# Front of a selective-scan layer: the next chunk's input is turned and split ahead of the last two narrow products

## The chip, the cores and the metric

The kernel runs on one core of a Trainium2 chip. The metric is the device time of one execution, in microseconds (us). TensorE (PE) multiplies matrices and transposes, VectorE (DVE) and ScalarE (ACT) do elementwise work, GpSimd (POOL) helps, and the queue of SyncE (SP) starts DMA transfers. Every engine runs its own program in its own order; they meet by semaphores only.

## The reference, cut to what matters

Four layers follow one another, each with a residual and a layer norm: attention, a feed-forward layer with ternary weights, a selective-scan (state-space) layer, and a mixture of experts. The change touches only the part of the third layer that stands ahead of its scan, called the front here:

```python
xz = jnp.einsum('ed,bld->bel', in_proj_w, hidden_states)      # 512 -> 2048 channels
x, z = jnp.split(xz, 2, axis=1)
x_conv = conv_b + sum(conv_w[:, k] * x_pad[:, :, k:k + l] for k in range(4))
x = silu(x_conv)
x_dbl = jnp.einsum('ed,bdl->bel', x_proj_w, x)                # 1024 -> 128 + 16 + 16
dt_low, Bm, Cm = jnp.split(x_dbl, [128, 144], axis=1)
dt = jnp.einsum('dr,brl->bdl', dt_proj_w, dt_low)
delta = jax.nn.softplus(dt + dt_proj_b)                       # x, silu(z), delta, B, C go to the scan
```

All is float32. `hidden_states` is 4 x 1024 x 512.

## The kernel before, in words

The kernel is one program of seven phases one behind another: attention, feed-forward, front, scan, routing, experts, final norm. The engines meet at a barrier between phases. The front (`front_body`) cuts the 4 x 1024 tokens into eight chunks of 512 tokens: B = 4 sequences b, HALVES = 2 halves h of each. Chunk number c = 2b + h, so c runs from 0 to 7. Within a chunk t runs over KC = 8 tiles of 128 channels.

A chunk does this:

- **Turn and split.** PE transposes the chunk's input `x_tok` (L1288): four slots of four 128x128 transposes, k = 0 to 3, 16 in all. ACT copies each slot to `xh`, rounded to the matmul's faster float type (L1202), and DVE subtracts to get the rest, `xl` (L1380). ACT hands the four slots back once `xl` is there (L1204, L1205).
- **Project.** For each tile t PE makes x and z as 12 matmuls each, high times high, high times low, low times high (L1253). ACT copies x out to `pre` (L1146 to L1151) and writes silu(z) to `sz` (L1155). DVE makes the convolution of four taps (L1341, L1344), ACT its silu, `xs` (`silu_x`, L1163).
- **Narrow.** For each tile PE multiplies `xs` into `low_acc` (`narrow`, L1267) and after every fourth tile four small products into `bc_acc` (L1271). In the code narrow(t - 2) stands behind the projection of tile t, so narrow(6) and narrow(7) are left for the chunk's end. When both are done PE signals `dbl_done`, and ACT copies the two sums to `dt_low` and `bc_parts` (L1228, L1229).
- **The step sizes come later.** While chunk c is projected, PE makes the step-size products of chunk c - 1 tile by tile (`step_size`, L1259) from `dt_low`; ACT adds the bias (L1172) and DVE takes the magnitude (L1368, L1370). The softplus of chunk c - 2 starts at the head of chunk c: ACT loads a table and does eight exponentials (L1184), loads another and does eight logarithms (L1191), and only then copies out the first x. DVE then combines them tile by tile (`pick`, L1352 to L1363) with help from POOL. ACT may overwrite a tile's `lin` (L1172) only after DVE's last step (L1363) on that tile.

What sets the order is the code's order on each engine and one ring of RING = 4 PSUM banks (`ring`). Transposes, x, z and step sizes take the ring's slots in turn, 4 + 3 x 8 = 28 uses per chunk. A use may start when the use four places before it was handed back by ACT (`ring_free`). The first slot of the next chunk's transposes therefore needs the step size of t = 6 handed back, the second and third x and z of t = 7, the fourth the step size of t = 7. Before the projections of a chunk start, PE waits until all four transposed slots were handed back (`ring_free` at `use(b, h, KD) + RING`).

PE, ACT and DVE write chunks 0 and 1 out (`turn(0, first=True)`) and run the other three pairs in a loop of three passes. SP writes the last pair out as well. The input of a chunk is loaded by SP two chunks ahead (L1062), as soon as the buffer's last transposes are done.

Of the kernel before, what the change touches and what calls it, by code (L numbers as in the profile page):

```python
# [4 lines left out]
F32 = mybir.dt.float32  # L5
# [949 lines left out]
def front_body(nc, x2, conv_w, conv_b, xpT, dpT, dp_b, xs_d, sz_d, dt_d, bc_d, shared):  # L955
# [11 lines left out]
    with ExitStack() as ctx:  # L967
# [58 lines left out]
        def chunk_no(b, h):  # L1026
            return b * HALVES + h

        def use(b, h, u):
            return chunk_no(b, h) * USES + u  # L1030

        def exists(first, h, lag):

            return not first or h >= lag
# [92 lines left out]
        def _(act):  # L1127
# [65 lines left out]
            def turn(b, first=False):  # L1193
                for h in range(HALVES):
                    c0 = chunk_no(b, h)
                    lag = exists(first, h, 1)
                    if first and h == 0:
                        split_weights(0)
                        split_weights(1)
                    for k in range(KD):  # L1200
                        act.wait_ge(ring_full, use(b, h, TURN + k) + 1)
                        act.activation(xh[:, k], ring[k % RING][:], ACT.Copy).then_inc(xh_done, 1)  # L1202
                    for k in range(KD):
                        act.wait_ge(xl_done, c0 * KD + k + 1)  # L1204
                        act.sem_inc(ring_free, 1)  # L1205
                    if first and h == 0:
                        for i in range(2, len(COLS)):
                            split_weights(i)
                        act.wait_ge(loaded, 16 * 5)
                        act.wait_ge(wl_done, len(COLS))  # L1210
                    if exists(first, h, 2):
                        exps(c0 - 2)
                        logs(c0 - 2)
                    for t in range(KC):
                        project_out(b, h, t)
                        if lag:
                            step_size((c0 - 1) * KC + t, t, ring[(DT + 3 * t) % RING], use(b, h, DT + 3 * t) + 1)
                        else:

                            act.wait_ge(ring_free, use(b, h, DT + 3 * t) + RING)  # L1220
                            act.sem_inc(ring_free, 1)
                        if t:
                            silu_x(b, h, t - 1)
                        if t == 1 and lag:
                            take_bc(*back(b, h, 1))
                    silu_x(b, h, KC - 1)
                    act.wait_ge(dbl_done, c0 + 1)
                    act.activation(dt_low[:], low_acc[:], ACT.Copy).then_inc(dbl_free, 1)  # L1228
                    act.activation(bc_parts[:], bc_acc[:], ACT.Copy).then_inc(dbl_free, 1)  # L1229

            turn(0, first=True)
            with act.Fori(1, B) as b:
                turn(b)
            c = B * HALVES - 1
            for t in range(KC):
                step_size(c * KC + t, t, ring[t % RING], (c + 1) * USES + t + 1, last=True)
# [6 lines left out]
        @block.tensor  # L1243
        def _(pe):
            pe.wait_ge(const_made, 4 + OUT)
            pe.sem_inc(narrowed, OUT)

            def project(b, h, t):
                for u, col in ((X + 3 * t, t * P), (Z + 3 * t, DI + t * P)):
                    pe.wait_ge(ring_free, use(b, h, u) + 1)  # L1250
                    for k in range(KD):
                        for w, part in ((wh, xh), (wh, xl), (wl, xh)):
                            last = pe.matmul(ring[u % RING][:], w[:, k, col:col + P], part[:, k], start=k == 0 and w is wh and part is xh,  # L1253
                                             stop=k == KD - 1 and w is wl)
                    last.then_inc(ring_full, 1)

            def step_size(t, bank, used):
                pe.wait_ge(ring_free, used)
                pe.matmul(bank[:], w_dt[:, t * P:(t + 1) * P], dt_low[:], start=True, stop=True).then_inc(ring_full, 1)  # L1259

            def narrow(b, h, t):
                if t == 0:

                    pe.wait_ge(loaded, 16 * 5)
                    pe.wait_ge(dbl_free, 2 * chunk_no(b, h) + 2)
                pe.wait_ge(xs_done, chunk_no(b, h) * KC + t + 1)
                pe.matmul(low_acc[:], w_x[:, t, 0:DT_RANK], xs[:, t % OUT], start=t == 0, stop=t == KC - 1)  # L1267
                if t % OUT == OUT - 1:

                    for g in range(OUT):  # L1270
                        last = pe.matmul(bc_acc[g * 2 * N_ST:(g + 1) * 2 * N_ST, :], w_x[:, t - OUT + 1 + g, DT_RANK:], xs[:, g],  # L1271
                                         start=t < OUT, stop=t == KC - 1)
                    last.then_inc(narrowed, OUT)

            def add_parts(b, h):

                pe.wait_ge(dbl_free, 2 * chunk_no(b, h) + 4)
                pe.wait_ge(bc_copied, chunk_no(b, h) + 1)
                pe.matmul(bc_sum[:], adder[:], bc_parts[:], start=True, stop=True).then_inc(bc_summed, 1)

            def turn(b, first=False):
                for h in range(HALVES):
                    c0 = chunk_no(b, h)
                    pe.wait_ge(x_loaded[h], 16 * (b + 1))
                    for k in range(KD):
                        pe.wait_ge(ring_free, use(b, h, TURN + k) + 1)
                        for t in range(CT):
                            last = pe.transpose(ring[k % RING][:, t * P:(t + 1) * P], x_tok[:, h, t, k * P:(k + 1) * P], ident[:])  # L1288
                        last.then_inc(ring_full, 1)
                    if first and h == 0:  # L1290
                        pe.wait_ge(wl_done, 2)

                    pe.wait_ge(ring_free, use(b, h, KD) + RING)
                    for t in range(KC):
                        if first and h == 0 and t == BANK // P:

                            pe.wait_ge(wl_done, len(COLS))
                        project(b, h, t)
                        if exists(first, h, 1):
                            if t == 0:  # L1300

                                pe.wait_ge(dbl_free, 2 * c0 + 1)
                            step_size(t, ring[(DT + 3 * t) % RING], use(b, h, DT + 3 * t) + 1)
                            if t == 0:
                                add_parts(*back(b, h, 1))
                        else:
                            pe.wait_ge(ring_full, use(b, h, DT + 3 * t))
                            pe.sem_inc(ring_full, 1)
                        if t >= 2:
                            narrow(b, h, t - 2)  # L1310
                    narrow(b, h, KC - 2)
                    narrow(b, h, KC - 1)
                    pe.wait_ge(narrowed, (c0 + 1) * KC + OUT)
                    pe.sem_inc(dbl_done, 1)

            turn(0, first=True)
            with pe.Fori(1, B) as b:
                turn(b)
            pe.wait_ge(dbl_free, 2 * B * HALVES + 1)
            add_parts(B - 1, HALVES - 1)  # L1320
            for t in range(KC):
                step_size(t, ring[t % RING], B * HALVES * USES + t + 1)

        @block.vector
        def _(dve):
# [46 lines left out]
            def turn(b, first=False):  # L1372
                for h in range(HALVES):
                    c0 = chunk_no(b, h)
                    if first and h == 0:
                        split_weights(0)
                        split_weights(1)
                    for k in range(KD):
                        dve.wait_ge(xh_done, c0 * KD + k + 1)
                        dve.tensor_tensor(xl[:, k], ring[k % RING][:], xh[:, k].bitcast(F32), ALU.subtract).then_inc(xl_done, 1)  # L1380
                    if first and h == 0:
# [11 lines left out]
            with dve.Fori(1, B) as b:  # L1393
                turn(b)
            n0 = B * HALVES * KC
            for t in range(KC):

# [1075 lines left out]
```

## Time and profile before

| what | value |
|---|---|
| time, median of 3 runs | 4599.97 us (4595.36 to 4608.78) |
| the profiled execution's own time | 4609.02 us |
| its span in the trace | 4607.5 us |
| busy over the whole span | PE 84%, DVE 62%, POOL 51%, ACT 49% |
| the front in the trace | from about 1917 us to 2593 us |

The profiled execution is 9.05 us above the median of the three runs, and 1.5 us of it lie outside the span. Starts below are microseconds from the span's start. A PE row of a float32 matmul counts two records where the program has one, so x2 is one narrow product, x16 with 128x128 is one chunk's transposes, and the four small products into `bc_acc` are x8.

### The profile page before, as it was taken

How to read it: one execution, taken by the hardware profiler on the slowest of the kernel's cores; microseconds unless marked ns; L12 is line 12 of the kernel's file. 1: busy time of each engine (PE TensorE's matmuls, PEld its weight loads, DVE VectorE, ACT ScalarE, POOL GpSimd, SP SyncE). 2: the span in 40 equal slices, each digit the busy share in tenths (PEclk: the TensorE clock that was granted, in tenths of full speed). 3: DMA queues.
4: the chain of work that ended last, by engine and by line, in shares of the span. 5: the costliest groups of instructions: out<-in, count | busy, mean ns of one | idle time of the engine just before them, and what ended most of it. 6: DMA issues, size and time to landing. Idle time of an engine off the chain costs nothing. (4 is left out here: it accounts for less than half of the span.)

```text
span 4607.5 us, 58764 instructions
## 1 busy us (share of the span) xinstructions
PE 3882.9 (84%) x20711; PEld 2558.0 (56%) x20711; DVE 2841.8 (62%) x4125; ACT 2274.0 (49%) x4063; POOL 2358.1 (51%) x1129
## 2 busy tenths in 40 slices
PE   8999999999859999799897299999999996993661
PEld 4444444444437777666564277777777775781220
DVE  2553554544442222348786799999999996683115
ACT  1342433423422222244545399999999996331110
POOL 4762663634402222102222699999999996421220
PEclk8999999999879999899998599999999998996885
DMA  3122221231230110222221413221222112557997
GB/s 119 51 52 64 74 63 47 57 92 28 83 112 19 36 36 19 72 76 104 97 90 72 165 38 110 74 100 48 85 99 81 67 37 93 196 182 238 294 282 236
DMA packets 185152, 447.99 MB, mean 97 GB/s; under 512 B 18160, under 2 KB 19824, under 8 KB 183888
## 3 DMA queue, kind: packets, MB, share of 16 engines
q1 hardware_dynamic: 162432, 376.33, 24.5%
q0 software_dynamic: 18256, 60.19, 4.7%
q10 hardware_dynamic: 4224, 8.39, 0.5%
q8 instruction: 136, 2.23, 0.2%
q14 instruction: 104, 0.85, 0.1%
HBM read 266.31 MB, written 127.94 MB: 86 GB/s over the span
## 5 line engine op out<-in xcount | busy, mean ns | idle before, releaser
L1541 POOL TENSOR_TENSOR sc_hb<-sc_w,sc_b_all 128x2048 f32<-128x2048 f32 x256 | 1157.0, 4553 | 33.0 <-PE sc_turn L1613 17.5
L1575 ACT ACTIVATE sc_decay<-sc_dt,sc_a_neg 128x512 f32<-128x512 f32 x1024 | 819.4, 800 | 36.5 <-DVE sc_hb L1680 32.4
L1565 ACT ACTIVATE sc_h_T<-sc_turn,sc_c_col 128x512 f32<-128x512 f32 x1024 | 810.4, 791 | 2.5 <-PE sc_turn L1613 2.1
L1613 PE MATMUL sc_turn<-sc_ident,sc_hb 128*128 128x128 f32 x4096 | 659.0, 284 | 118.3 <-ACT sc_h_T L1565 54.7
L1613 PEld LDWEIGHTS sc_turn<-sc_ident,sc_hb 128*128 128x128 f32 x4096 | 441.2, 141 | 346.4 <-ACT sc_h_T L1565 222.7
L1680 DVE TENSOR_TENSOR_SCAN sc_hb<-sc_decay,sc_hb 128x512 f32<-128x512 f32 x512 | 602.8, 1217 | 11.8 <-POOL sc_hb L1541 4.9
L1680 DVE TENSOR_TENSOR_SCAN sc_hb<-sc_decay,sc_state,sc_hb 128x512 f32<-128x512 f32 x512 | 609.4, 1264 | 0.4 <-issue 0.3
L1619 PE MATMUL sc_y_acc<-sc_ident,sc_h_T 128*128 128x128 f32 x4096 | 598.6, 273 | 0.0
L318 POOL TENSOR_TENSOR at_probs<-at_probs 128x1536 f32<-128x1536 f32 (+1 forms) x96 | 297.3, 3097 | 472.2 <-PE at_o_acc L497 362.6
L401 ACT ACTIVATE at_probs<-at_sc_T 128x512 f32<-128x512 f32 (+3 forms) x768 | 328.9, 501 | 349.6 <-PE at_l_acc L507 230.6
L1619 PEld LDWEIGHTS sc_y_acc<-sc_ident,sc_h_T 128*128 128x128 f32 x4096 | 478.2, 141 | 0.1
L748 POOL TENSOR_TENSOR ff_hl<-ff_hid,ff_hh 128x512 fp32r<-128x512 f32 x88 | 113.4, 1289 | 467.1 <-ACT ff_hh L781 467.1
L593 DVE TENSOR_REDUCE at_max_col<-at_misc 128x1 f32<-128x128 f32 (+3 forms) x256 | 116.1, 486 | 329.2 <-PE at_misc L459 327.8
L593 DVE TENSOR_REDUCE at_part_max<-at_misc 128x1 f32<-128x512 f32 (+3 forms) x512 | 268.3, 583 | 78.0 <-PE at_misc L456 43.3
L486 PE MATMUL at_sc_T<-at_q_st,at_k_st 97*128 97x512 f32 (+3 forms) x768 | 298.0, 434 | 19.6 <-ACT at_probs L401 13.7
L1112 POOL TENSOR_SCALAR fr_series<-shared 128x512 f32<-128x512 f32 x56 | 55.7, 994 | 499.1 <-ACT shared L1184 307.1
L904 DVE TENSOR_TENSOR ff_hid<-ff_up,ff_gate 128x512 f32<-128x512 f32 x88 | 60.8, 691 | 391.1 <-ACT ff_gate L776 391.1
L456 PE MATMUL at_misc<-at_k_st,at_q_st 96*128 96x512 f32 (+3 forms) x768 | 284.0, 429 | 6.2 <-DVE at_part_max L593 3.8
L436 PE MATMUL at_misc<-shared 128*128 128x512 f32 x512 | 232.6, 609 | 14.8 <-DMA shared<-in_xT 14.8
L1253 PE MATMUL fr_ring<-fr_xh,fr_wh 128*128 128x512 f32 x512 | 224.5, 438 | 19.8 <-ACTq L1205 16.4
L486 PEld LDWEIGHTS at_sc_T<-at_q_st,at_k_st 97*128 97x128 f32 x768 | 154.2, 203 | 136.6 <-ACT at_probs L401 102.0
L1253 PE MATMUL fr_ring<-fr_xl,fr_wh 128*128 128x512 f32 x512 | 205.4, 401 | 0.0
(262 smaller groups left out, 6878.6 us busy)
## 6 DMA issues: line engine op xcount, KB each, us to landing
ex_w<-in_w SPq DMA_DIRECT2D x32, 1536.0 KB, 10.6
sc_b_all<-bc_d SPq DMA_DIRECT2D x32, 1024.0 KB, 12.0
ex_w<-in_w SPq DMA_DIRECT2D x32, 768.0 KB, 14.1
at_q_st<-at_high SPq DMA_DIRECT2D x128, 128.0 KB, 3.2
sz_d<-fr_sz SPq DMA_DIRECT2D x64, 256.0 KB, 2.0
xs_d<-fr_xs SPq DMA_DIRECT2D x64, 256.0 KB, 2.0
dt_d<-shared SPq DMA_DIRECT2D x64, 256.0 KB, 2.1
sc_dt<-dt_d SPq DMA_DIRECT2D x16, 1024.0 KB, 5.1
```

The costliest lines, as they stand in the source:

```text
L318: pool.tensor_tensor(first, first, second, ALU.add).then_inc(pair_added, 1)
L401: act.activation(probs[:, r % PROBS, h, q0:], sc_T[score_of(b, i, s, h) % SC][:, q0:], ACT.Exp, scale=SCALE)\
L456: last = pe.matmul(bank[:, 0:nk], q_st[0:STACK, j % 2, h, qt * P:(qt + 1) * P], k_st[0:STACK, j % 2, h, k0:k0 + nk], start=True, stop=not ...
L486: last = pe.matmul(sc_T[score_of(b, i, s, h) % SC][:, q0:], k_st[:, g % 2, h, kt * P:(kt + 1) * P], q_st[:, g % 2, h, qb * BANK + q0:(qb + ...
L593: dve.tensor_reduce(dst, misc[bank_of(b, v)][:, 0:nk], AX, ALU.max).then_inc(misc_free[bank_of(b, v)], 1)
L1253: last = pe.matmul(ring[u % RING][:], w[:, k, col:col + P], part[:, k], start=k == 0 and w is wh and part is xh, stop=k == KD - 1 and w is wl)
L1541: pool.tensor_tensor(hb[:, n % STATE_SLOTS], w[:, i % 2], b_all[:, i // 2, n].unsqueeze(1).broadcast_to([P, GROUP, CHUNK]), ALU.mult)\
L1565: act.activation(h_T[:, (n * BLOCKS + k) % TURN_SLOTS], turn_b[k % 2][:], ACT.Copy, scale=c_col[:, i // 2, k, n:n + 1]).then_inc(h_T_done, 1)
L1575: act.activation(decay[c % 2][:], dt[:, i % 2, c], ACT.Exp, scale=a_neg[:, i % 2 * GROUP + c, n:n + 1]).then_inc(decay_done, 1)
L1613: last = pe.transpose(turn_b[k % 2][:, c], hb[:, n % STATE_SLOTS, c, k * P:(k + 1) * P], ident[:])
L1619: last = pe.matmul(y_acc[c][:, k * P:(k + 1) * P], h_T[:, (n * BLOCKS + k) % TURN_SLOTS, c], ident[:], start=False, stop=n == N_ST - 1 and ...
L1680: dve.tensor_tensor_scan(hb[:, n % STATE_SLOTS, c], decay[c % 2][:], hb[:, n % STATE_SLOTS, c], state[:, i % 2 * GROUP + c, n:n + 1] if i ...
```

## The change

The transposes of a chunk, their copies to `xh` and the subtractions to `xl` are moved to the end of the chunk before. On PE they stand between narrow(5) and narrow(6). On ACT the four copies stand between the silu of tile 6 and the silu of tile 7, and the hand-back of the four slots behind the silu of tile 7. On DVE the four subtractions stand behind the last tile's magnitude. Chunk 0 keeps them at its head, and chunk 7 has none to do at its end. Because the last chunk differs, the last pair of chunks is written out on PE, ACT and DVE, and their loop makes two passes.

```diff
+        def following(b, h):
+            return (b, h + 1) if h + 1 < HALVES else (b + 1, 0)
...
+            def high(b, h):
+                for k in range(KD):
+                    act.wait_ge(ring_full, use(b, h, TURN + k) + 1)
+                    act.activation(xh[:, k], ring[k % RING][:], ACT.Copy).then_inc(xh_done, 1)
+
+            def free_turned(b, h):
+                for k in range(KD):
+                    act.wait_ge(xl_done, chunk_no(b, h) * KD + k + 1)
+                    act.sem_inc(ring_free, 1)
...
+                    if more:
+                        high(*following(b, h))
                     silu_x(b, h, KC - 1)
+                    if more:
+                        free_turned(*following(b, h))
                     act.wait_ge(dbl_done, c0 + 1)
                     act.activation(dt_low[:], low_acc[:], ACT.Copy).then_inc(dbl_free, 1)
                     act.activation(bc_parts[:], bc_acc[:], ACT.Copy).then_inc(dbl_free, 1)
...
             turn(0, first=True)
-            with act.Fori(1, B) as b:
+            with act.Fori(1, B - 1) as b:
                 turn(b)
+            turn(B - 1, last=True)
...
+            def turn_x(b, h):
+                pe.wait_ge(x_loaded[h], 16 * (b + 1))
+                for k in range(KD):
+                    pe.wait_ge(ring_free, use(b, h, TURN + k) + 1)
+                    for t in range(CT):
+                        done = pe.transpose(ring[k % RING][:, t * P:(t + 1) * P], x_tok[:, h, t, k * P:(k + 1) * P], ident[:])
+                    done.then_inc(ring_full, 1)
...
+                    if not (last and h == HALVES - 1):
+                        turn_x(*following(b, h))
                     narrow(b, h, KC - 2)
                     narrow(b, h, KC - 1)
                     pe.wait_ge(narrowed, (c0 + 1) * KC + OUT)
                     pe.sem_inc(dbl_done, 1)
...
+            def low(b, h):
+                for k in range(KD):
+                    dve.wait_ge(xh_done, chunk_no(b, h) * KD + k + 1)
+                    dve.tensor_tensor(xl[:, k], ring[k % RING][:], xh[:, k].bitcast(F32), ALU.subtract).then_inc(xl_done, 1)
...
                         convolve(b, h, t)
                         if exists(first, h, 1):
                             magnitude((c0 - 1) * KC + t, t)
+                    if not (last and h == HALVES - 1):
+                        low(*following(b, h))
```

ScalarE at the end of a looped chunk, from the silu of tile 6 to the exponentials of the next chunk, before (`fr_xs` is the silu, `fr_xh` the high part of the next chunk's input, REGISTER_ALU and ISA rows compute or carry waits):

```order
L1163 ACTIVATE fr_xs<-fr_conv 128x512
L1159 REGISTER_ALU
L1163 ACTIVATE fr_xs<-fr_conv 128x512
L1227 REGISTER_ALU
L1228 ACTIVATE fr_dt_low<-fr_low_acc 128x512
L1229 ACTIVATE fr_bc_parts<-fr_bc_acc 128x512
...
L1202 ACTIVATE fr_xh<-fr_ring 128x512
L1204 ISA
L1204 REGISTER_ALU x3
L1184 ACT_TABLE_LOAD
L1184 ACTIVATE shared<-shared 128x512 x8
```

The same place now:

```order
L1167 ACTIVATE fr_xs<-fr_conv 128x512
L1199 ISA
L1200 ACTIVATE fr_xh<-fr_ring 128x512
...
L1200 ACTIVATE fr_xh<-fr_ring 128x512
L1163 REGISTER_ALU
L1167 ACTIVATE fr_xs<-fr_conv 128x512
L1204 ISA
L1204 REGISTER_ALU x3
L1242 ACTIVATE fr_dt_low<-fr_low_acc 128x512
L1243 ACTIVATE fr_bc_parts<-fr_bc_acc 128x512
L1188 ACT_TABLE_LOAD
```

The four copies to `xh` moved from between `bc_parts` and the table load to between the two silus. The wait for `xl` (L1204) moved with them, ahead of `dt_low`.

TensorE at the end of chunk 1, in front of the loop, before (`fr_low_acc` is narrow, `fr_bc_acc` the small products, `fr_x_tok` the transposes):

```order
L1259 MATMUL fr_ring<-fr_dt_low,fr_w_dt 128x512
L1267 MATMUL fr_low_acc<-fr_xs,fr_w_x 128x512 x3
L1271 MATMUL fr_bc_acc<-fr_xs,fr_w_x 32x512 x4
L1317 UNCONDITIONAL_BRANCH
L1317 ISA
L1286 ISA
L1288 MATMUL fr_ring<-fr_ident,fr_x_tok 128x128 x4
```

The same place now:

```order
L1274 MATMUL fr_ring<-fr_dt_low,fr_w_dt 128x512
L1282 MATMUL fr_low_acc<-fr_xs,fr_w_x 128x512
L1301 MATMUL fr_ring<-fr_ident,fr_x_tok 128x128 x16
L1282 MATMUL fr_low_acc<-fr_xs,fr_w_x 128x512 x2
L1286 MATMUL fr_bc_acc<-fr_xs,fr_w_x 32x512 x4
L1337 UNCONDITIONAL_BRANCH
```

All 16 transposes moved from behind the loop's branch to between the first and the second of the three narrow products; behind the small products PE now goes straight to the projections.

## Rows read from the trace of the kernel before

**Rows 1.** Waits of the front: who <- for whom: us, times, longest.
```profile
ACT shared L1172 <- DVE shared L1363: 158.8, 39, 5.1
```

**Rows 2.** Waits of DVE alone, 2073 to 2129 us (chunk 2).
```profile
DVE fr_conv L1341 <- ACT fr_pre L1151: 2.5, 1, 2.5
```

**Rows 3.** Timeline, chunk 2 to 3: start, us, engine, line, work, [idle <-releaser].
```profile
2121.69 1.02 PE L1267 MATMUL fr_low_acc<-fr_xs,fr_w_x 128*128 128x512 f32 x2
...
2124.90 0.69 ACT L1172 ACTIVATE shared<-fr_ring,fr_db 128x512 f32<-128x512 f32 x1 [3.27 <-DVE shared L1363]
...
2125.85 0.63 ACT L1163 ACTIVATE fr_xs<-fr_conv 128x512 f32<-128x512 f32 x1 [0.26 <-ACT shared L1172]
...
2126.53 1.66 PE L1267 MATMUL fr_low_acc<-fr_xs,fr_w_x 128*128 128x512 f32 x2 [3.82 <-ACT fr_xs L1163]
...
2127.72 0.63 ACT L1163 ACTIVATE fr_xs<-fr_conv 128x512 f32<-128x512 f32 x1 [1.25 <-DVE fr_conv L1344]
2128.32 0.43 DVE L1370 TENSOR_SCALAR shared<-shared 128x512 f32<-128x512 f32 x1
...
2128.41 2.08 PE L1267 MATMUL fr_low_acc<-fr_xs,fr_w_x 128*128 128x512 f32 x2 [0.22 <-ACT fr_xs L1163]
2130.41 1.06 PE L1271 MATMUL fr_bc_acc<-fr_xs,fr_w_x 128*32 128x512 f32 x8
2131.63 0.60 ACT L1228 ACTIVATE fr_dt_low<-fr_low_acc 128x512 f32<-128x512 f32 x1 [3.28 <-PEq L1314]
2131.80 1.96 PE L1288 MATMUL fr_ring<-fr_ident,fr_x_tok 128*128 128x128 f32 x16 [0.32 <-PE fr_bc_acc L1271]
2132.13 0.59 ACT L1229 ACTIVATE fr_bc_parts<-fr_bc_acc 128x512 f32<-128x512 f32 x1
2132.61 2.08 ACT L1202 ACTIVATE fr_xh<-fr_ring 128x512 fp32r<-128x512 f32 x4
2133.24 2.48 DVE L1380 TENSOR_TENSOR fr_xl<-fr_ring,fr_xh 128x512 fp32r<-128x512 f32 x4 [4.49 <-ACT fr_xh L1202]
2135.83 1.28 ACT L1184 ACT_TABLE_LOAD   x1 [1.15 <-DVE fr_xl L1380]
2135.90 0.50 PE L1253 MATMUL fr_ring<-fr_xh,fr_wh 128*128 128x512 f32 x1 [2.15 <-ACTq L1205]
```

**Rows 4.** Timeline, the head of chunk 3.
```profile
2143.14 1.02 PE L1259 MATMUL fr_ring<-fr_dt_low,fr_w_dt 128*128 128x512 f32 x2
2145.07 0.51 PE L1253 MATMUL fr_ring<-fr_xh,fr_wh 128*128 128x512 f32 x1
2146.99 0.57 ACT L1151 ACTIVATE fr_pre<-fr_ring 128x512 f32<-128x512 f32 x1
...
2150.77 0.59 PE L1259 MATMUL fr_ring<-fr_dt_low,fr_w_dt 128*128 128x512 f32 x1
```

**Rows 5.** Timeline, chunk 3 to 4 (the loop's branch lies between).
```profile
2206.72 0.59 ACT L1229 ACTIVATE fr_bc_parts<-fr_bc_acc 128x512 f32<-128x512 f32 x1
...
2207.57 2.06 ACT L1202 ACTIVATE fr_xh<-fr_ring 128x512 fp32r<-128x512 f32 x4 [0.26 <-PE fr_ring L1288]
...
2210.88 1.28 ACT L1184 ACT_TABLE_LOAD   x1 [1.24 <-DVE fr_xl L1380]
```

**Rows 6.** Timeline, chunk 1 to 2 (the loop is entered between).
```profile
2054.20 1.98 PE L1267 MATMUL fr_low_acc<-fr_xs,fr_w_x 128*128 128x512 f32 x4 [0.74 <-ACT fr_xs L1163]
...
2057.34 0.60 ACT L1228 ACTIVATE fr_dt_low<-fr_low_acc 128x512 f32<-128x512 f32 x1 [2.67 <-PEq L1314]
...
2061.71 1.28 ACT L1184 ACT_TABLE_LOAD   x1 [1.24 <-DVE fr_xl L1380]
```

**Rows 7.** Timeline of PE, chunk 0 to 1.
```profile
1985.12 1.98 PE L1267 MATMUL fr_low_acc<-fr_xs,fr_w_x 128*128 128x512 f32 x4 [0.26 <-ACT fr_xs L1163]
...
1992.44 0.50 PE L1253 MATMUL fr_ring<-fr_xh,fr_wh 128*128 128x512 f32 x1 [2.08 <-ACTq L1205]
...
1999.69 1.02 PE L1259 MATMUL fr_ring<-fr_dt_low,fr_w_dt 128*128 128x512 f32 x2
```

More of the change, by code:

```diff
@@ L1191, in logs, with turn @@
                     act.activation(dt[:, t], e_t, ACT.Ln, bias=1.0).then_inc(log_done, 1)
-            def turn(b, first=False):
+            def high(b, h):
[6 more added lines that the diff above has]
+                    act.sem_inc(ring_free, 1)
+            def turn(b, first=False, last=False):
                 for h in range(HALVES):
@@ L1196, in turn @@
                     lag = exists(first, h, 1)
+                    more = not (last and h == HALVES - 1)
                     if first and h == 0:
@@ L1199, in turn @@
                         split_weights(1)
[L1200 to L1206, printed above, removed]
+                        high(b, h)
+                        free_turned(b, h)
                         for i in range(2, len(COLS)):
@@ L1279, in add_parts, with turn @@
                 pe.matmul(bc_sum[:], adder[:], bc_parts[:], start=True, stop=True).then_inc(bc_summed, 1)
-            def turn(b, first=False):
+            def turn_x(b, h):
[5 more added lines that the diff above has]
+                    done.then_inc(ring_full, 1)
+            def turn(b, first=False, last=False):
                 for h in range(HALVES):
                     c0 = chunk_no(b, h)
[L1284 to L1289, printed above, removed]
                     if first and h == 0:
+                        turn_x(b, h)
                         pe.wait_ge(wl_done, 2)
@@ L1316, in _ @@
             turn(0, first=True)
-            with pe.Fori(1, B) as b:
+            with pe.Fori(1, B - 1) as b:
                 turn(b)
+            turn(B - 1, last=True)
             pe.wait_ge(dbl_free, 2 * B * HALVES + 1)
@@ L1370, in magnitude, with turn @@
                 dve.tensor_scalar(lin_t, lin_t, 0.0, None, ALU.max).then_inc(relu_done, 1)
-            def turn(b, first=False):
+            def low(b, h):
+                for k in range(KD):
+                    dve.wait_ge(xh_done, chunk_no(b, h) * KD + k + 1)
+                    dve.tensor_tensor(xl[:, k], ring[k % RING][:], xh[:, k].bitcast(F32), ALU.subtract).then_inc(xl_done, 1)
+            def turn(b, first=False, last=False):
                 for h in range(HALVES):
@@ L1377, in turn @@
                         split_weights(1)
[L1378 to L1381, printed above, removed]
+                        low(b, h)
                         for i in range(2, len(COLS)):
@@ L1390, in turn @@
                             magnitude((c0 - 1) * KC + t, t)
+                    if not (last and h == HALVES - 1):
+                        low(*following(b, h))
             turn(0, first=True)
-            with dve.Fori(1, B) as b:
+            with dve.Fori(1, B - 1) as b:
                 turn(b)
+            turn(B - 1, last=True)
             n0 = B * HALVES * KC
```

## The prediction, on record before the changed kernel ran

> **What bounds the kernel now.** The views were read from the outside in: the waits of the whole front, the waits of one engine inside a chunk, then the timeline of each passage from a chunk to the next, which I call boundary 1 (chunk 0 to 1) to boundary 7.
>
> The waits show ACT standing 158.8 us before its step-size copy until DVE's last softplus step is through [rows 1]. So DVE, not PE, sets the pace where the softplus runs (chunks 2 to 7). Inside chunk 2, DVE waits for ACT only once, 2.5 us before the first convolution, and from there never again for another engine [rows 2]; chunks 3 to 7 read the same. A chunk's length is therefore DVE's unbroken block plus what lies from DVE's last convolution to the first one of the next chunk. Only that second part can be changed here.
>
> That part is a chain [rows 3]: last convolution, silu of tile 7 (2127.72), narrow(7) (2128.41), small products (2130.41), `dt_low` (2131.63), `bc_parts` (2132.13), four `xh` copies (2132.61), `xl` (2133.24 to 2135.72), table load (2135.83). Then come exponentials, logarithms, first x copy (2146.99) [rows 4] and DVE's first convolution. PE starts projecting at 2135.90, but that is not what DVE waits for: ACT takes x of tile 0 at 2146.99, when PE has already begun tile 1 (2145.07) [rows 4]. What counts at boundaries 2 to 7 is how early ACT reaches the table load. Chunks 0 and 1 have no softplus; there PE sets the pace, and at boundary 1 the start of PE's projection counts.
>
> **The change, part by part.** *Boundary 3, what goes:* today `bc_parts` is followed by `xh` at 2132.61 and by the table load at 2135.83. With `xh` and `xl` gone from between, the load can stand at 2132.61: 3.22 us [rows 3].
>
> *What comes in:* four `xh` copies now stand between the two silus. ACT's copies follow each other at .50 (2131.63 to 2132.13) [rows 3]. The silu of tile 6 starts at 2125.85, so five steps later, at 2128.35, tile 7's silu starts, against 2127.72: 0.63 us later. Narrow(7) and all behind it shift by as much. Net 3.22 - 0.63 = 2.59.
>
> *Are the transposes there in time?* PE stands idle for 3.82 us after narrow(5) [rows 3]. The first three slots are free by then; 12 transposes take three quarters of 1.96, 1.5 us. The fourth slot is handed back when ACT's L1172 ends, 2125.59; its four transposes take 0.5 and end near 2126.2, before narrow(6) at 2126.53 and before the fourth copy at 2127.85. Queued behind them on PE are narrow(6) and (7), on ACT the silu of tile 7; only the 0.63 results. DVE's `xl` starts when its last magnitude ends, 2128.75, and lasts 2.48, to 2131.23; ACT's hand-back then precedes `dt_low`, which stands at 2131.63 + 0.63 = 2132.26. It hides with 1 us to spare. SP's load of the input comes earlier with the hand-back and has two chunks of time.
>
> *The other boundaries.* 5 and 7 read like 3. At 4 and 6 the loop branches: from `bc_parts` (2206.72) to `xh` it takes 0.85 where 0.48 is usual [rows 3, 5], so I charge ACT's table load the whole 0.37, a bound, since a wait on PE lies in it too. Stretch removed: 2210.88 - 2207.57 = 3.31; silu delayed 0.70 by the same step; net 2.6. Five boundaries: 13.0 us.
>
> *Boundary 2.* No stall of DVE precedes it, so PE is free at 2054.20 - 0.74 = 2053.46 [rows 6]. The transposes run to 2055.4; the fourth copy starts at 2055.6, tile 7's silu at 2056.1; narrow(7) at 2056.8 takes half of 1.98 and the small products 1.06 [rows 3, 6]. `dt_low` follows at 2059.0, against 2057.34, the table load 1.1 later, at 2060.1, against 2061.71: 1.6 us.
>
> *Boundary 1.* PE is free at 1985.12 - 0.26 = 1984.86 [rows 7]. Transposes to 1986.8, tile 7's silu 1987.5 to 1988.1, narrow(7) to 1989.2, small products to 1990.25, then the projection, against 1992.44: 2.2 us. The projection's first 24 products last 7.25 there (to 1999.69) [rows 7]; at the head of chunk 3 also 7.24, but 5.70 one tile on [rows 4]. The 7.2 is a stretch at 1.2 GHz behind an idle of 2.1 us; at full clock it is 5.7. Here that idle shrinks to 0.4, so I count 1.55 more: 3.7.
>
> *Sum:* 13.0 + 1.6 + 3.7 = 18.3 us. The end of chunk 7, the scan and all behind it only move forward. From the profiled execution, 4609.02 - 18.3 = 4590.7; the runs' median lies 9.05 lower, and the same sum gives 4581.7.
>
> *Bounds of what no row shows.* The clock at narrow(7): it takes 2.0 at 1.2 GHz [rows 3], against 0.99 at full clock [rows 6]. Now the idle of 3.8 us ahead of it is cut into two, of about 1.7 and 1.5 us, by transposes and narrow(6). Idles of 2.1 us were followed by half clock [rows 3, 7]; 1.7 lies nearer to that than to 0.3, so I take half clock. At full clock `dt_low` would come up to 0.9 earlier at boundary 3 before `xl`'s end holds it, and some 1.4 at the four others: 6.5 us more gain. On the other side: the clock spell of boundary 1 could stay (1.55 less), one could appear at boundary 2 (1.6 less), and ACT could pay the 0.26 us of a wait answered late [rows 5] three times at each of the five others (3.9 less): 11.2. The written-out last pair: 0.37 less at boundary 6 if the branch's cost goes; on the other side chunk 1 is written out too, and PE's first 24 products there last 7.25 against the loop's 7.24 [rows 4, 7], 0.01 more. I take 0.
>
> A rule that speaks against the change: in rows 3 each ACT row starts in program order, the silu as soon as its input is there. The Trainium skill ("TensorE: Matmul & The Clock Gate", Architectural detail) states that ScalarE is a strict first-in-first-out queue, so a ready silu can't overtake a copy that waits; the trace agrees. With that rule one late slot of transposes delays the whole chain; without it the 0.63 would be nothing and the gain 5 x 0.63 = 3.2 us greater.
>
> **The rivals.**
> - *Full clock at the chunk's end* (more gain). For: PE now works in what was one long idle. Against: two idles of 1.5 us and more remain. 18.3 + 6.5 = 24.8: 4575.
> - *ACT's queue is slower than its rows* (same side, smaller). Each copy waits for PE's slot and each `xl` hand-back for DVE; the late answers and clock spells above come together. 18.3 - 7.1 = 11.2: 4588.8, which counts as no change. For: ACT's chain has more handshakes in it now. Against: three of the four slots are ready long before.
> - *The change does not act:* the fourth slot is free so late that the copies end up where they were. It would need that slot 3.2 us later than 2125.59; it depends only on L1363, which the change doesn't touch. 4600.
> - *PE becomes the bound at half clock* (slower). PE now starts a chunk near 2132.2 (small products at 2130.41 + 0.63 + 1.06), 3.7 us earlier than 2135.90, and is 5.2 ahead if the clock spell goes as well, but the second tile's z needs a slot that ACT gives back only after its first x copy, near 2147.56 - 2.6 = 2144.96. PE has x of tile 1 done by 2145.07 - 5.2 + 2.85 = 2142.7 and stands 2.3 us: a new idle in every chunk, and each such idle has cost a spell of 1.54 [rows 4]. PE has slack: it is done with the last step size by about 2121.8 and ACT takes it at 2124.90 [rows 3], 3.1 us. Slack and gain together, 3.1 + 2.6, pay for 3.7 spells a chunk. From the fourth on chunks get longer; six in each of chunks 2 to 7 would cost 6 x (6 x 1.54 - 5.7) = 21 us, less the 3.7 of boundary 1: 4617. Against: before the change there are only two spells a chunk. The Trainium skill (same page, HAM oscillation) warns that bursts with pauses between them can go on alternating between the clocks; the spells in rows 3 and 4 agree, the number per chunk decides.
>
> **How the numbers follow.** Forecast 4581.7, own range 4577 to 4586: 0.52. Full clock, 4575: 0.18. Slower queue, 4588.8: 0.22. No effect, 4600: 0.03. PE bound, 4617: 0.05. The range for 8 in 10 reaches from the full-clock case less 2 us of noise, 4573, to 4592, past the slower queue. 0.3% of 4600 is 13.8 us, about what a measurement of this kernel tells from no change; so faster (below 4586.2) is 0.52 + 0.18 = 0.70, the same 0.22 + 0.03 = 0.25, slower 0.05.
>
> **What would show it.** In the changed profile: (1) twelve transposes directly behind narrow(5), four more behind ACT's L1172 and before narrow(6); (2) tile 7's silu some 0.6 to 0.7 us later after tile 6's than before, about 2.5 us; (3) the exponentials' table load right behind `bc_parts`; (4) DVE still without a wait from its first convolution to its last, and its block no longer; (5) the chunks' first convolutions 2.6 us closer together from chunk 3 on; (6) chunk 1's first 24 products in 5.7 us. If PE's step-size products come after DVE is ready for them, PE has become the bound; if the `xl` hand-back ends after narrow(7)'s products, the split is the new wait; if ACT's table load stands well behind `bc_parts`, the branch or the waits were underpriced.

## The result and the profile after

The changed kernel took 4570.32 us (median of 5 runs, 4555.11 to 4577.49); the kernel before took 4595.36 us in the 5 runs beside it (4593.6 to 4608.78). The ratio is 0.9939, with a 95% interval of 0.992 to 0.9957: the time fell by 0.6%, clear of the noise. The forecast amounted to 0.9960 (4581.7 / 4599.97), just outside this interval; one of the three later comparisons has it inside. The time lies below the range of 4573 to 4592.

The first lines of the changed kernel's page: its span, and busy time, share of the span and instructions of each engine.

```profile
span 4553.6 us, 58498 instructions
...
PE 3859.4 (85%) x20711; PEld 2547.5 (56%) x20711; DVE 2840.4 (62%) x4125; ACT 2271.8 (50%) x4063; POOL 2358.4 (52%) x1129
```

The profiled execution took 4555.11 us, 53.9 less than the profiled one before. Most of that difference is no gain of the change. Measured from SP's first input load of the front to the scan's first POOL instruction, the front took 675.8 us before and 652.4 after, 23.4 less. What lies ahead of it took 1917.4 and 1909.4, and what lies behind it 2014.3 and 1991.7, though no instruction was changed there.

The waits of the changed kernel from chunk 2 on (2060 to 2525 us; who <- for whom: us in total, times, longest).

```profile
ACT shared L1176 <- DVE shared L1384: 135.7, 40, 5.1
...
DVE fr_small L1373 <- ACT shared L1188: 19.7, 5, 5.1
...
```

Those of DVE alone in its chunk 2.

```profile
DVE fr_conv L1362 <- ACT fr_pre L1155: 2.5, 1, 2.5
DVE shared L1381 <- DVE fr_series L1375: 1.3, 7, 0.2
```

ACT still waits for DVE ahead of its step-size copy (L1172 in [rows 1], L1176 now), and DVE still stands once, 2.5 us, before a chunk's first convolution and then not again for another engine, as in [rows 2]. PE has not become the bound. DVE's block from a chunk's first convolution to its last takes 51.3 us in chunks 2 to 7, before and after. What it now waits longer for is the exponentials (`fr_small` <- L1188, once at a chunk's head, 5.1 us at the longest where it was 2.1): it is done earlier there, since `xl` no longer stands in that place. All that changed in chunks 2 to 7 is the passage between them.

Boundary 3 of the changed kernel, the answer to [rows 3] (start, us, engine, line, work, [idle <-releaser]).

```profile
2109.59 1.02 PE L1282 MATMUL fr_low_acc<-fr_xs,fr_w_x 128*128 128x512 f32 x2
...
2110.45 1.47 PE L1301 MATMUL fr_ring<-fr_ident,fr_x_tok 128*128 128x128 f32 x12
...
2112.24 0.66 PE L1301 MATMUL fr_ring<-fr_ident,fr_x_tok 128*128 128x128 f32 x4 [0.32 <-ACTq L1178]
2112.40 0.63 ACT L1167 ACTIVATE fr_xs<-fr_conv 128x512 f32<-128x512 f32 x1 [0.26 <-ACT shared L1176]
2112.93 2.04 ACT L1200 ACTIVATE fr_xh<-fr_ring 128x512 fp32r<-128x512 f32 x4
2113.08 1.12 PE L1282 MATMUL fr_low_acc<-fr_xs,fr_w_x 128*128 128x512 f32 x2 [0.18 <-ACT fr_xs L1167]
...
2114.84 0.65 ACT L1167 ACTIVATE fr_xs<-fr_conv 128x512 f32<-128x512 f32 x1
2115.22 2.48 DVE L1396 TENSOR_TENSOR fr_xl<-fr_ring,fr_xh 128x512 fp32r<-128x512 f32 x4
2115.54 1.12 PE L1282 MATMUL fr_low_acc<-fr_xs,fr_w_x 128*128 128x512 f32 x2 [1.34 <-ACT fr_xs L1167]
2116.60 1.06 PE L1286 MATMUL fr_bc_acc<-fr_xs,fr_w_x 128*32 128x512 f32 x8
2117.82 0.60 ACT L1242 ACTIVATE fr_dt_low<-fr_low_acc 128x512 f32<-128x512 f32 x1 [2.33 <-PEq L1334]
...
2118.32 0.59 ACT L1243 ACTIVATE fr_bc_parts<-fr_bc_acc 128x512 f32<-128x512 f32 x1
2118.93 1.28 ACT L1188 ACT_TABLE_LOAD   x1
```

The transposes stand where they were expected, twelve behind narrow(5), four behind ACT's hand-back. Tile 7's silu starts 2.44 us after tile 6's; before, 1.87. The table load starts 0.61 after `bc_parts`; before, 3.70. The row to look at is narrow(7): 1.12 us, where the forecast had 2.0.

Boundary 5 of the same kernel, the same rows.

```profile
2250.32 1.47 PE L1301 MATMUL fr_ring<-fr_ident,fr_x_tok 128*128 128x128 f32 x12
...
2253.63 0.66 PE L1301 MATMUL fr_ring<-fr_ident,fr_x_tok 128*128 128x128 f32 x4 [1.83 <-ACTq L1178]
...
2254.47 1.64 PE L1282 MATMUL fr_low_acc<-fr_xs,fr_w_x 128*128 128x512 f32 x2 [0.18 <-ACT fr_xs L1167]
...
2256.93 2.07 PE L1282 MATMUL fr_low_acc<-fr_xs,fr_w_x 128*128 128x512 f32 x2 [0.82 <-ACT fr_xs L1167]
...
2258.93 1.94 PE L1286 MATMUL fr_bc_acc<-fr_xs,fr_w_x 128*32 128x512 f32 x8
...
2261.03 0.60 ACT L1242 ACTIVATE fr_dt_low<-fr_low_acc 128x512 f32<-128x512 f32 x1 [4.15 <-PEq L1334]
...
2261.52 0.59 ACT L1243 ACTIVATE fr_bc_parts<-fr_bc_acc 128x512 f32<-128x512 f32 x1
...
2262.13 1.28 ACT L1188 ACT_TABLE_LOAD   x1
...
2263.42 3.76 ACT L1188 ACTIVATE shared<-shared 128x512 f32<-128x512 f32 x7
```

Here narrow(7) takes 2.07, and the small products 1.94 instead of 1.06. From the last convolution's start to the next first one, boundary 3 lasts 19.35 us and boundary 5 21.17. The difference lies ahead of `dt_low`: 6.48 us after the last convolution's start there, 8.31 here.

Where the clock fell shows in windows of the same kernel: chunk 2 some 12 us after PE's first product of it, chunk 2's end, the same two places of chunk 4 (busy time of each engine with instructions, granted TensorE clock, DMA share, GB/s; 1.00 is 2.4 GHz, 0.50 is 1.2 GHz).

```profile
2059.30:2067.30 8.00, 7.26 (x23) 5.47 (x24) 6.92 (x11) 5.09 (x10) 1.25 (x3) 0.79 0.27 99
2109.50:2118.00 8.50, 6.33 (x31) 2.74 (x29) 7.83 (x13) 3.99 (x9) 0.00 (x0) 1.00 0.35 126
2200.70:2208.70 8.00, 7.28 (x30) 5.57 (x31) 6.94 (x11) 4.96 (x10) 1.24 (x3) 1.00 0.27 99
2250.90:2261.00 10.10, 7.13 (x25) 2.08 (x23) 7.82 (x13) 3.78 (x7) 0.00 (x0) 0.70 0.26 93
```

PE at the earlier place of chunk 2 and of chunk 4.

```profile
2060.04 0.52 PE L1268 MATMUL fr_ring<-fr_xh,fr_wh 128*128 128x512 f32 x1 [1.76 <-ACT fr_pre L1155]
...
2201.42 0.50 PE L1268 MATMUL fr_ring<-fr_xh,fr_wh 128*128 128x512 f32 x1 [1.43 <-ACT fr_pre L1155]
```

These are the first products of tile 1's z. PE now starts a chunk earlier and stands there until ACT has made its first x copy. Before, PE stood there in chunks 5 to 7 only, for 1.0 to 1.1 us. Behind the idle chunk 2 has a spell of 1.2 GHz (products 0.43 us apart, where chunk 4 has 0.23) and none at its end; chunk 4 the other way round. The early spell is free for the pace: DVE sets it there, PE only arrives later at the end. A spell at the end lies in the chain to `dt_low` and costs 1.8 us.

Chunk by chunk, from the rows of DVE's convolutions (us from the start of a chunk's last convolution to the first one of the next):

| boundary | 1 | 2 | 3 | 4 | 5 | 6 | 7 | 3 to 7 |
|---|---|---|---|---|---|---|---|---|
| before | 15.93 | 23.68 | 22.81 | 23.68 | 23.31 | 23.94 | 23.43 | 117.2 |
| after | 12.61 | 22.02 | 19.35 | 19.39 | 21.17 | 21.20 | 19.35 | 100.5 |

### The profile page after: what moved, and what is told of

Same layout as the page of the kernel before. It is cut to its first block and busy times, and to the rows that moved or that the text cites. A ratio compares the mean times of both kernels' runs of the same rounds, so it can differ in the third digit from the quotient of the medians.

```text
span 4553.6 us, 58498 instructions
## 1 busy us (share of the span) xinstructions
PE 3859.4 (85%) x20711; PEld 2547.5 (56%) x20711; DVE 2840.4 (62%) x4125; ACT 2271.8 (50%) x4063; POOL 2358.4 (52%) x1129
## 5 line engine op out<-in xcount | busy, mean ns | idle before, releaser
L1567 POOL TENSOR_TENSOR sc_hb<-sc_w,sc_b_all 128x2048 f32<-128x2048 f32 x256 | 1156.7, 4549 | 32.0 <-PE sc_turn L1639 16.3
```

Source lines behind the costliest of these rows:

```text
L1567: pool.tensor_tensor(hb[:, n % STATE_SLOTS], w[:, i % 2], b_all[:, i // 2, n].unsqueeze(1).broadcast_to([P, GROUP, CHUNK]), ALU.mult)\
```

## The experiments

Theory A: the passage is the chain that the prediction names; the 3.2 us between `bc_parts` and the table load are gone, and what was mis-sized is the clock at narrow(7). Rivals: the written-out last pair gives the gain (B); PE's earlier transposes give it, whatever ACT does (C); the rest lies outside the front (D).

| kernel | front, us | boundaries 3 to 7 | median, us | ratio to before, 95% |
|---|---|---|---|---|
| before | 675.8 | 117.2 | | |
| changed, four times | 652.4, 652.5, 653.0, 653.1 | 100.5 each | 4570.3, 4564.5, 4576.5, 4563.7 | 0.9939, 0.9922, 0.995, 0.9928 |
| written out alone | 675.7 | 117.1 | 4595.1 | 0.9992 (0.9982 to 1.0003) |
| PE's part alone | 674.8 | 112.4 | 4587.3 | 0.9986 (0.9972 to 0.9999) |
| silu first | 651.4 | 99.3 | 4570.5 | 0.9932 (0.9915 to 0.995) |
| PE kept busy | 651.9 | 96.9 | 4572.4 | 0.995 (0.9933 to 0.9967) |
| both | 646.6 | 93.9 | 4559.8 | 0.9925 (0.9909 to 0.9941) |
| both, spared where PE is late | 644.0 | 93.9 | 4557.2 | 0.9916 (0.9899 to 0.9933) |

### The changed kernel again

No edit. It ran again beside the experiments of each group.

> The changed kernel once more, unchanged. The front is measured from SP's first load of the input to the first POOL row of the scan: 675.8 us in the trace of before, 652.4 us in the first trace of the changed kernel. Theory A (the gain sits in the front, at the boundaries between chunks; what the first two traces differ by outside the front, 30 us, is chance): front 648 to 657, outside the front nearer to before, and a ratio near 0.995. Theory B (the change also shortens what lies outside the front): front as above and again some 30 us less outside it. At a boundary whose narrow(7) runs at half clock the first convolution of the next chunk comes about 1.8 us later than at one that runs at full clock.

> The changed kernel a third time, beside the two others. If the time falls by what the front falls (23.4 us), the ratio is 0.9949; the second comparison gave 0.9922 with an upper end of 0.994. Theory A (chance outside the front, whose length differed by 24 us among six traces): a ratio between 0.993 and 0.997. Theory B (some 10 us more are gained outside the front): 0.991 to 0.993.

> The changed kernel once more, beside the kernel with both alterations. Front 651 to 654, ratio 0.993 to 0.997; two of the boundaries 3 to 7 at half clock in narrow(7).

Measured: fronts of 652.5, 653.0 and 653.1 us; ratios of 0.9922 (0.9904 to 0.994), 0.995 (0.9933 to 0.9967) and 0.9928 (0.991 to 0.9946). The fronts came as expected; the first of these ratios lies below the 0.995 expected for it, the last just below its 0.993. Over the four traces, 20 passages of boundaries 3 to 7: three at full clock and two at half clock in each, the half ones at boundaries 5 and 6 in two traces and at 4 and 6 in the other two. Where PE stood 0.3 to 0.4 us ahead of the fourth transposed slot, narrow(7) ran at full clock, in ten of ten. Where it stood 1.8 to 1.9 us, it ran at 1.2 GHz in eight of ten. So the idle is not the whole of it: at boundary 5 of the third and of the fourth trace an idle of 1.88 and 1.85 us was followed by a narrow(7) of 1.12.

### The last pair written out, nothing else

```diff
             turn(0, first=True)
-            with act.Fori(1, B) as b:
+            with act.Fori(1, B - 1) as b:
                 turn(b)
+            turn(B - 1)
```

The same on PE and DVE, in the kernel before.

> The kernel before with one thing of the change alone: the last pair of chunks is written out behind a loop of two passes; transposes, copies and subtractions stay where they were. Theory A (written-out code costs and gives nothing but the branch): front 672 to 677, ratio 1.000, boundary 6 shorter by 0 to 0.4 us. Rival (the written-out pair is a part of the gain): front at or below 670, with the difference in chunks 6 and 7.

Its boundary 6, where the loop branched before and no longer does, on ACT:

```profile
2358.16 0.59 ACT L1229 ACTIVATE fr_bc_parts<-fr_bc_acc 128x512 f32<-128x512 f32 x1
2358.74 2.06 ACT L1202 ACTIVATE fr_xh<-fr_ring 128x512 fp32r<-128x512 f32 x4
...
2361.96 1.28 ACT L1184 ACT_TABLE_LOAD   x1 [1.15 <-DVE fr_xl L1382]
```

From `bc_parts` to `xh` it is 0.58 and to the load 3.80; before the same boundary took 4.15 to the load, and boundary 4, which has its branch still, 0.85 to `xh` [rows 5]. The branch was worth 0.35, once. The front is 675.7. B falls.

### PE's and DVE's part alone

ACT makes the four copies and the hand-back where it made them before, behind `bc_parts`.

```diff
-                    if more:
-                        high(*following(b, h))
                     silu_x(b, h, KC - 1)
-                    if more:
-                        free_turned(*following(b, h))
                     act.wait_ge(dbl_done, c0 + 1)
...
+                    if more:
+                        high(*following(b, h))
+                        free_turned(*following(b, h))
```

> The changed kernel with ScalarE's part undone: PE transposes early as in the change, but ACT makes the four copies and hands the slots back behind bc_parts, so the subtractions of DVE follow there too. Theory A (what counts is how early ACT reaches the exponentials' table load; PE's work was hidden anyway): the 3.2 us between bc_parts and the table load are back, boundaries 1 and 2 lose about 1.2 us each against before because the narrow products stand behind the transposes, boundaries 3 to 7 lie 0 to 1.8 us below before by the clock of narrow(7); front 668 to 678, ratio near 1.000. Rival (PE's 2 us of transposes per chunk were what stood in the way): front 655 to 662, ratio near 0.996.

ACT at boundary 5 of this kernel:

```profile
2280.03 0.60 ACT L1238 ACTIVATE fr_dt_low<-fr_low_acc 128x512 f32<-128x512 f32 x1 [4.15 <-PEq L1333]
2280.53 0.59 ACT L1239 ACTIVATE fr_bc_parts<-fr_bc_acc 128x512 f32<-128x512 f32 x1
2281.00 2.07 ACT L1200 ACTIVATE fr_xh<-fr_ring 128x512 fp32r<-128x512 f32 x4
2284.23 1.28 ACT L1188 ACT_TABLE_LOAD   x1 [1.15 <-DVE fr_xl L1395]
```

The 3.7 us between `bc_parts` and the load are back (3.7 to 4.1 at every boundary). The front falls by 1.0 us only, so C falls too. Boundaries 3 to 7 still lose 4.8 us, 0.3 of it the branch, nearly all the rest ahead of `dt_low`: from the last convolution to `dt_low` boundary 3 takes 5.90 instead of 6.85, boundary 6 5.90 instead of 7.57. That is PE's clock alone, without the silu's delay. Boundaries 1 and 2 lose 1.4 and 0.7 of it again, where PE has no idle to put the transposes into, and the stretch from chunk 7's `bc_parts` to the next load was 2.1 longer.

### Tile 7's silu ahead of the copies

```diff
-                    if more:
-                        high(*following(b, h))
                     silu_x(b, h, KC - 1)
                     if more:
-                        free_turned(*following(b, h))
+                        high(*following(b, h))
                     act.wait_ge(dbl_done, c0 + 1)
                     act.activation(dt_low[:], low_acc[:], ACT.Copy).then_inc(dbl_free, 1)
                     act.activation(bc_parts[:], bc_acc[:], ACT.Copy).then_inc(dbl_free, 1)
+                    if more:
+                        free_turned(*following(b, h))
```

> The changed kernel with ACT's order at the chunk's end altered: silu of tile 7 first, then the four copies to xh, dt_low, bc_parts, and only then the hand-back of the four slots. Theory A (the four copies cost the chain what they delay the silu of tile 7, 0.6 us): at boundaries 2 to 7 the table load comes 0.5 to 0.6 us earlier after the last convolution than in the changed kernel at the same clock, boundary 1 loses 0.4 because the hand-back stands behind bc_parts; front about 3 us shorter than the changed kernel's, 646 to 654. Rival (the subtractions, now later, become what the table load or the projection waits for): the hand-back ends after bc_parts, the table load is no earlier, front 652 to 660.

Its boundary 4:

```profile
2190.79 0.63 ACT L1167 ACTIVATE fr_xs<-fr_conv 128x512 f32<-128x512 f32 x1 [1.18 <-DVE fr_conv L1365]
2191.33 2.04 ACT L1200 ACTIVATE fr_xh<-fr_ring 128x512 fp32r<-128x512 f32 x4
2191.47 2.07 PE L1282 MATMUL fr_low_acc<-fr_xs,fr_w_x 128*128 128x512 f32 x2 [0.61 <-ACT fr_xs L1167]
2193.48 1.94 PE L1286 MATMUL fr_bc_acc<-fr_xs,fr_w_x 128*32 128x512 f32 x8
2195.57 0.60 ACT L1240 ACTIVATE fr_dt_low<-fr_low_acc 128x512 f32<-128x512 f32 x1 [2.20 <-PEq L1334]
```

The silu starts 1.80 us after tile 6's again, not 2.45, and at equal clock `dt_low` comes 0.6 us sooner after the last convolution: 7.71 against 8.37 at 1.2 GHz, 5.90 against 6.48 at full clock. But PE ran its narrow(7) at 1.2 GHz in four of the five passages. Five times 0.6 would be 3.0 us; boundaries 3 to 7 gave 1.2, because the clock took the rest. Against the changed kernel boundary 1 gained 0.6, where a loss of 0.4 was expected, and boundary 2 gained 0.9. Chunk 7's end lost 1.1 to the clock: `dt_low` came 7.71 after the last convolution, with no copies in its way.

### PE kept busy in its idles

Matmuls into a bank of their own, whose result nobody reads: four ahead of the fourth transposed slot, four ahead of narrow(7), eight at the end of chunk 7.

```diff
+            def warm(n):
+                for i in range(n):
+                    pe.matmul(spare[:], wh[:, 0, 0:P], wl[:, 0, 0:BANK], start=True, stop=True)
...
-                        turn_x(*following(b, h))
+                        turn_x(*following(b, h), 4)
+                    else:
+                        warm(8)
                     narrow(b, h, KC - 2)
+                    warm(4)
                     narrow(b, h, KC - 1)
```

> The changed kernel with PE kept busy at a chunk's end: four matmuls of split weights into a spare PSUM bank before the fourth slot's transposes and four more between narrow(6) and narrow(7); at the end of chunk 7 eight before narrow(6). Their results are read by nobody. Theory A (the two long boundaries, 21.2 us from the last convolution's start to the next chunk's first against 19.4 at the others, are long only because narrow(7) and the small products run at 1.2 GHz after PE's idle): all of boundaries 3 to 7 come to 19.2 to 19.6, dt_low 6.5 after the last convolution's start everywhere, front 648 to 650. Rival (the half clock has another cause, or the extra matmuls push narrow(7) back): boundaries stay at 21.2 or all grow, front 652 to 658.

PE at boundary 5 of this kernel, and below it a window over the same stretch (columns as above; the clock is the third from the end):

```profile
2255.88 1.18 PE L1299 MATMUL fr_spare<-fr_wl,fr_wh 128*128 128x512 f32 x4
...
2258.04 0.66 PE L1308 MATMUL fr_ring<-fr_ident,fr_x_tok 128*128 128x128 f32 x4 [0.98 <-ACTq L1179]
...
2261.35 1.12 PE L1283 MATMUL fr_low_acc<-fr_xs,fr_w_x 128*128 128x512 f32 x2 [0.41 <-ACT fr_xs L1168]
2262.40 1.06 PE L1287 MATMUL fr_bc_acc<-fr_xs,fr_w_x 128*32 128x512 f32 x8
```

```profile
2253.60:2263.60 10.00, 8.29 (x39) 4.13 (x37) 9.50 (x16) 3.91 (x8) 0.00 (x0) 1.00 0.39 144
```

The clock stays at 1.00 here, narrow(7) takes 1.12 at all five, and boundaries 3 to 7 last 19.36, 19.39, 19.36, 19.39 and 19.35. This is the clock alone, with the work in its place: where the changed kernel has a full-clock passage it has the same 19.35 to 19.39, elsewhere 21.2. Boundaries 1 and 2 lost 1.1 and 1.0 us: PE has no idle there, and the four matmuls ahead of narrow(7) lie in the path. At chunk 7's end twelve of them did not hold the clock: narrow(7) took 1.91, and `dt_low` came 7.40 after the last convolution, 0.8 later than in the changed kernel. So the front is 651.9, where 648 to 650 was expected.

### Both together, and a version for use

Silu first, with the extra matmuls: four ahead of the fourth slot, two ahead of narrow(7), eight at the end of chunk 7; in the last version none in chunks 0 and 1.

```diff
-                        turn_x(*following(b, h))
+                        turn_x(*following(b, h), 0 if first else 4)
...
-                    warm(2)
+                    warm(0 if first else 2)
```

> The kernel with the silu of tile 7 ahead of the four copies, and PE kept busy as well: four matmuls into a spare bank before the fourth slot's transposes, two between narrow(6) and narrow(7), eight at the end of chunk 7. Theory A (silu first gained 0.6 us per boundary at equal clock, and lost it again to half clock at four boundaries): dt_low 5.9 us after the last convolution's start at boundaries 3 to 7, chunks 2 to 6 70.1 us long, front 644 to 647, some 6 us below the changed kernel. Rival (the extra matmuls delay narrow(7) by their own 0.5 us or more): dt_low at 6.4 or later, front 648 to 653.

> The silu of tile 7 first, and PE kept busy, but only at the ends of chunks 2 to 7; at the ends of chunks 0 and 1, where PE has no idle to fill, the extra matmuls are left out. Theory A (there they only delayed narrow(6) and narrow(7)): chunks 0 and 1 back to 58.0 and 73.1 us, the others as with the extra matmuls everywhere, 70.1; front 643.5 to 645, some 31.5 us below the kernel before, ratio 0.992 to 0.994. Rival (chunk 2 then starts with a half-clock spell that it did not have): front 645 to 648.

PE and ACT at boundary 5 of the last version, and the window there:

```profile
2260.49 1.03 PE L1299 MATMUL fr_spare<-fr_wl,fr_wh 128*128 128x512 f32 x2
...
2261.12 0.63 ACT L1168 ACTIVATE fr_xs<-fr_conv 128x512 f32<-128x512 f32 x1 [1.25 <-DVE fr_conv L1375]
2261.66 2.04 ACT L1201 ACTIVATE fr_xh<-fr_ring 128x512 fp32r<-128x512 f32 x4
...
2261.81 1.12 PE L1283 MATMUL fr_low_acc<-fr_xs,fr_w_x 128*128 128x512 f32 x2 [0.29 <-ACT fr_xs L1168]
...
2264.09 0.60 ACT L1241 ACTIVATE fr_dt_low<-fr_low_acc 128x512 f32<-128x512 f32 x1 [0.38 <-PEq L1344]
```

```profile
2254.60:2264.10 9.50, 7.89 (x37) 3.78 (x36) 8.99 (x17) 4.10 (x9) 0.00 (x0) 1.00 0.42 154
```

Four matmuls ahead of the fourth slot and two ahead of narrow(7) at the ends of chunks 0 and 1 cost 1.4 us each in the kernel with both (boundaries of 13.39 and 22.54, without them 12.02 and 21.15); its front is 646.6, as expected. In the last version both hold at once: the silu stands directly behind its convolution, narrow(7) runs at full clock, at chunk 7's end too (1.13), and the five boundaries last 18.73 to 18.81 us each. The front is 644.0, 31.8 us shorter than before and 9.1 shorter than that of the changed kernel beside it. The medians beside each other are 4557.2 and 4563.7; the two ratios to before, 0.9916 (0.9899 to 0.9933) and 0.9928 (0.991 to 0.9946), overlap, so in the whole time the step from one to the other is not settled, while the front shows it.

## Why the prediction was right or wrong

The direction and the chain came as forecast; the clock at its end did not, and the time fell outside the range. From 4581.7 to 4570.3 are 11.4 us. The front gained 23.4 where 18.3 was summed: 5.1. The median of the kernel before was 4595.4 in the runs beside the changed one, 4.6 below the 4600.0 that the forecast started from; without this the time would have been 4574.9 and inside the range, with the gain still too large. The last 1.7 lie outside the front.

**The step that failed: half clock at narrow(7) at all five boundaries.** The term of 13.0 us for boundaries 3 to 7 came out at 16.7 (117.2 - 100.5). Its parts:

- *What was removed* from between `bc_parts` and the load was priced at 3.22 three times and 3.31 twice, 16.3 in all. Measured 3.09 at boundaries 3, 5, 7, and 3.55 and 3.53 at 4 and 6, 16.4 in all. Right in the sum. The branch, charged 0.37 at boundaries 4 and 6, did not show: the load starts 0.61 after `bc_parts` at every boundary.
- *The silu's delay* was priced at 0.63 to 0.70. Measured 0.56 to 0.63, 3.0 in all, and 0.6 in the "silu first" kernel at equal clock. Right.
- *The clock* was priced at nothing, since half clock was assumed before and after. Measured from the last convolution to `dt_low`, the five passages got shorter by 0.33 us in sum, where the silu's delay alone would make them 3.0 longer. So the clock gave 3.3 us, by full clock in three of the five; this is the term that was mis-sized.

The choice rested on one idle, that of boundary 3 [rows 3]: 3.82 us, cut into two of about 1.7 and 1.5. In half of the 20 passages the first came out at 1.8 to 1.9, and the forecast holds for eight of these ten. In the other half PE arrived 1.5 us later (narrow(5) 1.75 us ahead of the last convolution's start at boundary 3, 3.26 at boundary 5), and the idle was 0.3 to 0.4. In these ten passages, and in no other, a spell of 1.2 GHz had stood behind the idle ahead of tile 1's z. Such a spell costs what the one in [rows 4] does, 1.54. The prediction had this idle (2.3 us, in "PE becomes the bound") and that price, but only as a danger to the pace; that the spell also sets PE's arrival at the end was not followed. A spell in a chunk's first 24 products does not: chunk 5 has one in the first two traces (7.46 and 7.47 us), and its narrow(5) stands 3.3 ahead. What decides whether the spell comes stays open: it followed idles of 1.75 to 1.94 us, and did not follow those of 1.43 to 1.49 and of 1.95. With half clock in all five the table's 21.2 a passage would have given 117.2 - 5 x 21.2 = 11.2 us, with full clock in all 117.2 - 96.9 = 20.3 (the kernel whose PE is kept busy): the 13.0 and 19.5 of the forecast and its rival lie between, and the chip mixes them, three to two.

The Trainium skill ("TensorE: Matmul & The Clock Gate", HAM oscillation) describes PE going back and forth between its two clocks when bursts alternate with pauses. The trace agrees that it goes back and forth, with the spell early in chunk 2 (0.79) and at the end of chunk 4 (0.70).

**What was left out: chunk 7's end.** It was said to move forward only. It has no transposes, and its narrow products start where they did, but the clock rose sooner: the small products took 1.06 instead of 1.85, and from the last convolution to `dt_low` it is 6.56 instead of 7.64, 1.1 us. In the other three traces it is 6.53 to 6.70, in "silu first" 7.71 again; why, stays open.

**Boundary 1** was forecast at 3.7; chunk 1's first convolution came 3.68 closer to chunk 0's (61.87 to 58.19). PE there:

```profile
1979.81 1.12 PE L1282 MATMUL fr_low_acc<-fr_xs,fr_w_x 128*128 128x512 f32 x2 [0.49 <-ACT fr_xs L1167]
...
1982.27 0.47 PE L1268 MATMUL fr_ring<-fr_xh,fr_wh 128*128 128x512 f32 x1 [0.34 <-PE fr_bc_acc L1286]
...
1987.94 1.02 PE L1274 MATMUL fr_ring<-fr_dt_low,fr_w_dt 128*128 128x512 f32 x2
```

The 24 products last 5.67 (1982.27 to 1987.94) where they lasted 7.25 [rows 7], and the idle ahead of them is 0.34, as expected. **Boundary 2** was forecast at 1.6 and gave 1.66, and chunk 1's block got 0.3 shorter.

**The other points.** At boundary 3 `xl` ends at 2117.70, the small products at 2117.66, and `dt_low` starts at 2117.82; 0.16 behind the products, as at boundary 5 (2260.87 to 2261.03). The hand-back holds nothing, though at full clock only 0.12 us are left. No added wait of ACT showed ("ACT's queue is slower"). The rival "the change does not act" fell with the load's 0.61, "PE becomes the bound" with the 135.7 us that ACT still waits for DVE, though its idle came, once in a chunk. "Full clock at the chunk's end" is the rival that came in, for three passages in five. Of the six signs, five are there; the fifth, first convolutions 2.6 us closer, reads 3.5, 4.3, 2.2, 2.7 and 4.1.

**What stays open.** The front's 23.4 us are a ratio of 0.9949. The four comparisons gave 0.9922 to 0.995, so a few us more may lie outside the front (D holds for that much). In the traces the work behind the front took 1991 to 2014 us and the work ahead of it 1909 to 1919, in no order that follows the edits: written out alone, with the front unchanged, had 1918.9 and 1998.0. In a spread of some 20 us these traces can't show a few.

## What to carry to other kernels

When an engine has slack, ask not only how long it idles but where in its cycle a slow clock spell falls: here it was free where another engine sets the pace, and cost 1.8 us in the hand-off at the end. An idle read at one boundary is one draw: read it at every boundary, since the change in one place shifts what the clock does in the next. Copies that only feed later work belong behind the step that the hand-off waits for.

## What the hardware showed unexpectedly

- Matmuls whose results nobody reads paid for themselves at boundaries 3 to 7: four of them, 1.18 us in an idle of 1.8, and four more took narrow(7) from 2.07 to 1.12 and the small products from 1.94 to 1.06, and made five passages of 19.4 out of a mix of 19.4 and 21.2. Where PE had no idle (boundaries 1 and 2) they cost 1.1 and 1.0 us.
- The table load (1.28 us) started 0.02 us behind the end of the ACT instruction ahead of it: 0.61 behind `bc_parts`' start, whose own length is 0.59 (a copy there follows at 0.50). The first exponential started 1.29 after the load (2262.13 to 2263.42 at boundary 5).
- The Trainium skill ("ScalarE: Activation LUTs", What ACT_TABLE_LOAD costs) puts a switch of tables at about 1.28 us of load and another 1.38 of drain. The trace agrees on the load; no such drain is to be seen ahead of it or behind it at these boundaries, and the measurement decides.
